# Moving GpSimd's bias add on the residual rows from behind a group's eight scatters to ahead of them, in a fused cross-attention and mixture-of-experts kernel

### Which function is being tuned?

```python
# x (4, 1024, 256) f32; context (4, 77, 256); 16 heads; 8 experts, top 2
x = x + xattn(layernorm(x), ctx, ctx, mask, Wq, bq, Wk, bk, Wv, bv, Wo, bo)   # ... @ Wo.T + bo
x = x + moe(layernorm(x), gate_w, w1, b1, w2, b2, w3, b3, sw1, sw2, sw3)

def moe(xt):
    scores = softmax(xt @ gate_w.T)
    top_vals, idx = top_k(scores, 2)
    xs = xt[:, None, :] * weights[:, :, None]
    for e in range(8):
        y += sum(((silu(xs @ w1[e].T + b1[e])) @ w2[e].T + b2[e]) * (xs @ w3[e].T + b3[e]) * (idx == e))
    z = silu(xt @ sw1.T) * (xt @ sw2.T) @ sw3.T
    return y + z
```

### Which lines change?

In GpSimd's step the call that scatters group s-2 moves behind the bias add of group s. The add keeps its wait on the load of `xr` and its signal. Steps -1, 0 and 1 have no scatter between, so their order stays; in steps 2 to 7 it changes. The scatters of the last two groups follow after the steps and stay where they are.

```diff
@@ -631,8 +631,6 @@
                     scale_shift(g, mv2, ve2, ng2, rs2, nm2, ln2_mv, ln2_ve, ln2_rs, ln2_nm, xn2_ok)
                 if front:
                     scale_shift(s + 1, mv1, ve1, ng1, rs1, nm1, ln1_mv, ln1_ve, ln1_rs, ln1_nm, xn_ok)
-                if ffn and not (isinstance(g, int) and g == 0):
-                    scatter(g - 1)
                 if att:
 
                     xr_in.wait(pool, s)
@@ -641,6 +639,8 @@
                     nc.gpsimd.tensor_tensor(xr[:, :, :], xr[:, :, :],
                                             bo_sb[:, :].unsqueeze(1).broadcast_to([P, TT, D]),
                                             ALU.add).then_inc(xr_ok.sem, 1)
+                if ffn and not (isinstance(g, int) and g == 0):
+                    scatter(g - 1)
                 if isinstance(s, int) and s == 0:
                     for b in range(1, B):
                         kbd_blocks(b)
```

### What did one profiled run look like?

The page is one execution under the profiler, slowest core; times in us unless marked ns, Lnnn a source line. Parts: engine busy times, 40 slices in busy tenths (PEclk is TensorE's granted clock), DMA queues, the critical chain, the costliest instruction groups (busy, mean ns, idle before and its releaser), DMA issues.

```text
span 669.4 us, 13550 instructions
## 1 busy us (share of the span) xinstructions
PE 609.0 (91%) x4000; PEld 540.8 (81%) x4000; DVE 501.1 (75%) x1180; ACT 309.3 (46%) x631; POOL 225.5 (34%) x337
## 2 busy tenths in 40 slices
PE   5699999999988989898889989899999999999995
PEld 3598988888888878787778878788888788878884
DVE  4975868787888888778457667778888788856665
ACT  2244557566473847374564443334343334422221
POOL 3028110707151432534146501444444444430000
PEclk9899989998998999998998989999999999999999
DMA  7000222424230513228396965433333333338984
GB/s 256 32 2 31 65 94 64 160 64 160 64 143 17 165 58 111 79 81 293 119 379 227 335 209 182 145 103 104 104 98 104 96 106 104 104 112 287 316 282 149
DMA packets 58793, 93.74 MB, mean 140 GB/s; under 512 B 5768, under 2 KB 48008, under 8 KB 56424
## 3 DMA queue, kind: packets, MB, share of 16 engines
q1 hardware_dynamic: 50784, 72.55, 32.8%
q0 software_dynamic: 7136, 19.96, 8.2%
q10 hardware_dynamic: 808, 0.42, 0.3%
HBM read 54.09 MB, written 38.83 MB: 139 GB/s over the span
## 4 chain that ended last, share of the span: by engine, by line
PE 51%; DVE 17%; DMA 9%; issue 9%; ACT 9%; POOL 2%; SPq 1%; DVEq 0%; POOLq 0%; ACTq 0%
PE ps L1360 37%; PE ps L1437 5%; PE ps L1426 3%; DMA ys_scratch<-ye,yidx 3%; DVE prob L1009 2%; DMA xs<-xs_scratch 2%; PE ps L1634 2%; ACT xn L714 2%; PE ps L1353 2%; DVE st L909 2%; DMA w_raw<-in_w 2%; DVE mx L1002 1%; PE ps L1657 1%; ACT probT L707 1%; DVE gf L1216 1%
## 5 line engine op out<-in xcount | busy, mean ns | idle before, releaser
L1360 PE MATMUL ps<-we_sb,xsT 128*128 x426 | 110.4, 394 | 0.0
L680 POOL DMA_INDIRECT ys_scratch<-ye,yidx x71 | 69.6, 981 | 111.3 <-DMA ys_scratch<-ye,yidx 76.1
L1360 PE MATMUL ps<-x2t_sb,sw_sb 128*128 (+1 forms) x384 | 96.8, 403 | 0.7 <-DMA x2t_sb<-x2t_scratch 0.7
L1360 PEld LDWEIGHTS ps<-we_sb,xsT 128*128 128x128 f32 x426 | 75.2, 188 | 12.4
L1360 PEld LDWEIGHTS ps<-x2t_sb,sw_sb 128*128 128x128 f32 x384 | 72.8, 196 | 15.1 <-issue 0.9
L1437 PE MATMUL ps<-vblk,probT 128*128 128x102 f32 x640 | 80.4, 282 | 0.0
L1437 PEld LDWEIGHTS ps<-vblk,probT 128*128 128x128 f32 x640 | 78.2, 199 | 1.7 <-DVE attn L1030 0.2
L1360 PE MATMUL ps<-kbd,qT 128*128 128x308 f32 (+2 forms) x384 | 70.8, 333 | 8.2 <-DVE qT L1163 6.9
L707 ACT ACTIVATE probT<-ps 128x512 f32<-128x512 f32 (+1 forms) x96 | 47.3, 520 | 63.7 <-PE ps L1426 63.5
L872 ACT ACTIVATE hT<-ps 128x256 fp32r<-128x256 f32 x71 | 27.3, 385 | 105.4 <-PE ps L1657 105.4
L624 POOL DMA_INDIRECT xs_scratch<-scaled,posi x64 | 66.5, 1038 | 25.1 <-issue 16.8
(11 more groups left out here) (154 smaller groups left out, 1045.4 us busy)
## 6 DMA issues: line engine op xcount, KB each, us to landing
xs<-xs_scratch SPq DMA_DIRECT2D x71, 130.0 KB, 2.1
x2t_scratch<-x2T SPq DMA_DIRECT2D x8, 1024.0 KB, 4.2
x2t_sb<-x2t_scratch SPq DMA_DIRECT2D x8, 1024.0 KB, 7.2
xa<-in_x SPq DMA_DIRECT2D x8, 512.0 KB, 4.1
xr<-in_x SPq DMA_DIRECT2D x8, 512.0 KB, 4.6
x_scratch<-x SPq DMA_DIRECT2D x8, 512.0 KB, 3.2
x_sb<-x_scratch SPq DMA_DIRECT2D x8, 512.0 KB, 5.3
w_raw<-in_w SPq DMA_DIRECT2D x8, 512.0 KB, 4.1
```

What stands on the lines that cost most here:

```text
L680: pool.indirect_dma_start(ys_d, bass.IndirectOffsetOnAxis(yidx[:, j:j + 1], 0), ye[:, j, :], None).then_inc(y_out[j].sem, 16)
L1360: ins = nc.tensor.matmul(o, lhsT(a), rhs(b), start=first and n == 0, stop=last and n == len(PASSES) - 1, **kw)
```

### How fast was the old version?

| What | Value |
|---|---|
| Median of 3 runs | 673.88 us (673.02 to 676.25) |
| The profiled execution: its time | 671.64 us |
| The profiled execution: its span | 669.4 us |
| PE (TensorE) busy | 609.0 us, 91% |
| DVE (VectorE) busy | 501.1 us, 75% |
| ACT (ScalarE) busy | 309.3 us, 46% |
| POOL (GpSimd) busy | 225.5 us, 34% |

### Faster or slower?

Faster: a run takes 1.1% less time than it did.

The changed kernel took 667.59 us (median of 6 runs, 665.46 to 670.23), the kernel before 674.5 us (median of 6, 672.82 to 676.25). The ratio is 0.9886, with a 95% interval of 0.9856 to 0.9917. The profiled span is 663.3 us after 669.4 us.

What follows compares the result with a forecast made beforehand. The prediction took a tight loop of TensorE and VectorE to bind in steps 3 to 7. Ending posM's holds gives 1.04 + 2.71 + 2.10 + 2.17 = 8.0 us, taken as 7.5: 666.3 us, range 663.3 to 669.6.

Steps and rivals of the forecast that it cites:

- The sum: Time from posM's start to the next mx, steps 3 to 6, all falling to 3.63 us: 8.0 us gain, 7.5 taken.
- 0.6 us in step 4: Waiting for TensorE in step 4 that may stay after the change; the reason for taking 7.5 us, not 8.0.
- The new place: Add some 11.5 us earlier, behind the first layer norm's scales; VectorE reads PSUM there, mx and prob keep their times.
- The strongest way to the other side: Moved add holds VectorE's layer norm or softmax up to 2.37 us in six steps: 14 us back, near 680; slower 0.03.
- the 2.76 us that `onehot` loses: Hold of VectorE's product onehot in step 7; counted as no gain because the chain runs through the DMAs of x2T.

### Why was the prediction right?

**The cause.** The prediction said that the kernel would be faster because GpSimd's bias add no longer lies over a small product of VectorE. The measured gain is 1.14% (ratio 0.9886, 0.9856 to 0.9917; 674.5 to 667.59 us). Its main cause is shown: the add, with two operands in SBUF, held VectorE's `posM`, the product of two SBUF tiles, for up to 2.86 us in front of the queries that TensorE waited for. With the old order kept and the add cut to one column in 256 the kernel took 666.13 us against 673.84, a ratio of 0.9861, as good as with the change, and `posM` fell from 3.09 us to 0.28 us. So the place of the scatters brings nothing that these times can show. The old order with the whole add split into four instructions came to 0.9817 (0.975 to 0.9884), with `posM` at 0.83 us at most, though the four adds end later than the one did.

**The sum.** The prediction took from the table of before how far the next `mx` lay behind `posM`'s start, 4.67, 6.34, 5.73 and 5.80 us in steps 3 to 6, and expected 3.63 us in all of them. The changed kernel has 3.62 us in all four. It took 7.5 of the 8.0 us as gain, for it saw 0.6 us in step 4 that might be no hold. It was none: TensorE's granted clock fell to 0.50 as the scores began, and the 12 matmuls took 3.64 us where they take 2.07 to 2.09 us behind steps 2, 3 and 5. With 2.1 us for each of steps 4, 5 and 6 and 1.05 us for step 3 the holds cost 7.35 us; the ratio gives 0.0114 x 674.5 = 7.7 us, the medians 6.9 us.

**Luck in the size.** That the 7.5 us came out so closely is partly luck, for three things that the prediction put at nothing nearly cancel. The clock gives something back: between 110 and 290 us it fell to 0.50 three times in each profile of a kernel with the holds and once in each of the six without the full hold, and a fall costs 1.1 to 1.2 us, so some 2.2 us went with the holds (an estimate from these stretches; in 36 runs with the holds the mean clock was 0.975, in 32 without them 0.982). Step 7 takes some back: in the two profiled executions the shared experts start 8.3 us earlier (315.32 to 306.98), about 1.2 us less than 7.35 + 2.2. With step 7 left in the old order the way from `posM` of step 6 to the shared experts was 1.2 us shorter than in the changed kernel (36.37 against 37.59). The rest of the kernel, which the change doesn't touch, took 2.2 us longer from there on, so that the span is 6.1 us shorter. That is within what it varies by: from `posM` of the last group to the end it took 315.9 us before, 317.3 us in the changed kernel, and 315.9 to 319.2 us over the eight kernels profiled.

**Hold and price.** A hold of 2.86 us cost 2.1 us, one of 1.82 us (step 3) cost 1.05 us, and one of 0.6 us (the add in four pieces) cost nothing. The first 0.75 us are free: without a hold `qT` waits for ScalarE's half of its work anyway (0.26 us behind its first product), and TensorE has other matmuls to end for 0.48 us more once `qT` is there (271.54 to 272.02). The prediction got this right without saying so, because it measured from `posM`'s start to the next `mx` and did not count `posM`'s own 2.86 us four times.

**The new place.** The prediction said that VectorE reads PSUM under the add there and isn't held. In the changed kernel `mx` and `prob` took 1.17 us for two and 0.63 us, as elsewhere, and `logits`, a product of two SBUF tiles, started 0.96 us behind the add's end and took 0.19 us. The strongest way to the other side, up to 2.37 us in each of six steps, didn't come. A hold there would not even have cost its length: with the add made twice, `logits` was held for 1.32 to 1.34 us in steps 1 to 6 and the ratio was 0.9892 (0.9854 to 0.993), because VectorE idles for 2.5 us a little later, waiting for ScalarE. I had expected 3 to 8 us from that and was wrong, by pricing a hold at its length without asking what ends the next idle time.

**Step 7.** The prediction counted nothing for the 2.76 us that `onehot` loses there, as the chain runs through the DMAs of `x2t_sb`. With the new order in step 7 alone the ratio was 1.0026 (0.9995 to 1.0056), and TensorE's wait for that load grew from 0.68 to 4.55 us. With the new order everywhere but in step 7 it was 0.9866 (0.98 to 0.9932), as good as with the whole change.

**Said too widely.** The prediction had VectorE held while GpSimd reads and writes its two SBUF operands. Taken as seen in the profile this isn't exact: `posM` started 0.63 us ahead of the add's start as shown, had 0.23 us to run, and was held all the same. The last section has what the runs say of it.

### What carries over to other kernels?

Look for short VectorE operations whose longest is many times their usual length (`posM`: 0.22 to 3.10 us), and see whether their ends coincide with the end of a GpSimd instruction with two operands in SBUF. Such a GpSimd instruction belongs where VectorE works on PSUM, or where VectorE is about to wait for another engine; if it can't be moved, cut it into pieces: with the add in four, VectorE was held for 0.6 us at most and not for the length of all four. The price of a hold is read from its start to the next operation that the critical engine waits for, with and without it, and not from its length.

### What did the hardware show that I had not expected?

- The hold doesn't lie where the profile shows GpSimd's instruction. `posM` started 0.63 us ahead of the full add (steps 4 to 6), was held for 2.86 us and ended 0.1 us behind the add's end. It started 0.64 us ahead of the first of four adds, was held for 0.6 us and ended 0.2 us behind that add's start. It started 0.63 us ahead of an add of one column, was held for 0.05 us and ended 0.35 us ahead of the add's start. And 0.92 us ahead of the full add (step 2) it was not held. So the hold grows with the size of the add, and a claim made ahead and kept to the shown end is out. That the add is at work in SBUF some 0.6 us before its record starts and ends fits the two short adds roughly, but not the full one, whose hold it would end some 0.5 us too early. What sets it stays open.
- The Trainium skill ("SBUF — State Buffer", section "SBUF: two separate sides") says that the first to start keeps the shared ports for the whole instruction. By the starts that the profile shows the trace doesn't agree: `posM` started first, by 0.63 us, and was held. When the add truly started is not shown.
- An add of a constant to the same 128x1024 tile took 2.79 us, longer than the 2.37 us of the add of two tiles, and did not keep `posM` out: it took 0.74 us when it started 0.38 us into it. By the same section's rule, which counts every GpSimd operation that reads SBUF, it should have been held to the end, 2.40 us; the measurement decides. It is one case, in step 4; in the other steps `posM` or `onehot` started 0.58 to 0.69 us ahead and wasn't held either.
- GpSimd's scatters by indirect DMA run while `posM` does in the changed kernel, and did so in step 2 before; `posM` took 0.22 to 0.23 us under them.
